# A transformer layer on eight cores: K stacks copied inside SBUF, P times V for two tiles at once, transposed rows one product later, masks of two key blocks in one product

## The chip, the cores and the metric

The kernel runs on the 8 cores of one Trainium2 chip, each with its own half of the queries of one sequence. The time is that of the slowest core, in device microseconds. Cores 0 to 3 are one die, 4 to 7 the other.

## What is computed

A transformer layer of 4 sequences of 1024 tokens, 512 wide, 16 heads of 32: causal attention with a residual and a layer norm, then a gated feed-forward part between Walsh-Hadamard transforms, with a residual and a layer norm. What matters here is the attention:

```
qkv = x @ w_qkv                                   # x: 4 x 1024 x 512
scores = einsum('bqhd,bkhd->bhqk', q / sqrt(32), k)
scores = where(causal_mask, scores, NEG)
attn = softmax(scores, axis=-1)
out = einsum('bhqk,bkhd->bqhd', attn, v) @ w_out
x = layernorm(x + out)
x = layernorm(x + ffn(x))                         # fwht, up and gate, silu, fwht, down
```

## The kernel before, in words

Each core has 512 queries (every second token of its sequence) and all 1024 keys. Nothing passes between cores. Float32 products are made of two float32r parts (high, and the rest), in three passes.

**Projections.** JOBS is the list of products: Q in four blocks of 128 features, K in four blocks for the core's own tokens and four for the others, V in eight blocks of keys. TensorE makes a job, ScalarE copies its high part (job_high, L538), VectorE subtracts it for the low part (job_low, L686). Q and K land in stage_q and stage_k. SP stores each stage in memory (q_parts, k_parts; L403, L407), and load_pair (L366) reads them back as stacks: for a pair of heads, the parts low, high, high stand one under the other in three groups of 32 partitions, so that one product over 96 rows does the three passes. Both loads of a row of a stack are 128 KB (Q) and 256 KB (K), six DMAs per pair of heads. There are places for four pairs (PAIRS); the other four pairs follow in the loop. Row 97 of the K stack is ones, of the Q stack the negative row maximum, which load_max (L373) brings in for each head.

**Row products.** For the softmax the maximum of each query is needed first. ITEMS is the order of five row products per head (row, h, r; L911), a transposed row of maxima (turn, h; L899) and four products for the division (inverse, L902). A product writes one of two banks in turn and VectorE reads it (L743 with a mask, L747 without), so each waits until the one two before it has been read. The turn also waits for the minimum over halves (L751). In the order of before, turn h stands behind the first row product of head h + 1. The first BEFORE items run between the V products, from the third V job on, one behind each three matmuls; the others run in the loop, 9 in four tiles.

**The loop.** Forty tiles, five for each pair of heads (PIECES: one or two key blocks of each of two heads, 1024 columns or 512). For each tile g TensorE does one item, the scores of tile g (L965) with the masks of the diagonal blocks added by a product of the unit matrix and the mask (L969), the other items, and P times V (L983) of tile g - LAG, three behind. ScalarE takes exp (L590) from one of two pairs of banks to one of eight buffers. P times V of a pair of heads adds up in one bank, head 0 in rows 0 to 32 and head 1 in rows 64 to 96; ScalarE copies it out, SP moves it with small DMAs (L387, L389), VectorE divides. Score tile g waits for exp of g - 2, and the first tile of a pair for the maxima of its heads (max_ld).

**Around it.** SP's queue is in order: the input loads, wd_raw 2, the four Q stores, the K stores with pairs 0 and 1 between, a wait for all stores, the row of ones, load_max(0), pairs 2 and 3 with load_max between, then wd_raw 3, 0 and 1 (1 MB each, weights of the down product), wo, and the loop. GpSimd transforms the four parts of the down weights (butterfly, L493 and L498), in the order of QUARTERS; part 2 uses wd_raw 3 as its second buffer. The part from L1004 on (output product, norms, feed-forward) is not touched.

## Time and profile before

| | |
|---|---|
| median of 2 timed runs | 347.57 us (346.12, 349.02) |
| the profiled execution's own time | 344.95 us |
| its span (core 2, the slowest) | 343.2 us |
| the other cores | 334.8 to 342.1 us |
| busy, core 2: TensorE, VectorE, ScalarE, GpSimd | 94%, 42%, 41%, 50% |

PE is TensorE's matmuls, PEld its weight loads, DVE VectorE, ACT ScalarE, POOL GpSimd, SPq the queue from which DMAs are issued. A row of a timeline has the start in us, the length, the engine, the line, the operation, what is written and read, and the count of instructions merged; in brackets the idle time of the engine before it and what ended it. The ends of matmuls are modelled, so costs are read from start to start.

### The profile page before, as it was taken

The numbers are of one execution on the slowest core, as the hardware profiler recorded it, in microseconds if no ns is written. First come the engines' busy times: TensorE is split into PE (matmuls) and PEld (weight loads), VectorE is DVE, ScalarE is ACT, GpSimd is POOL, SyncE is SP. The second block draws the span as 40 slices with busy tenths as digits, with TensorE's granted clock in tenths as the row PEclk, the third lists the DMA queues.
The fourth block names the chain that finished last, engine by engine and source line by source line (L and its number), as shares of the span: only waits on it lengthen the run. The fifth ranks groups of instructions, "written<-read, shape, count | busy, mean of one in ns | idle before, by whom it ended". The sixth has DMA issues, their size and how long they took to land.

```text
span 343.2 us, 4314 instructions; the slowest of 8 cores (334.8 to 343.2 us)
## 1 busy us (share of the span) xinstructions
PE 323.2 (94%) x1593; PEld 237.5 (69%) x1593; DVE 144.5 (42%) x342; ACT 140.2 (41%) x209; POOL 173.1 (50%) x86
## 2 busy tenths in 40 slices
PE   4899998979999899999999899999999999999993
PEld 1688886857455455555576678888888888888882
DVE  0442615756466567565135533333230123222256
ACT  2224521213353455448783746556633251422210
POOL 4515399910999999992050128778653532000000
PEclk9699999995699999999999999999999999999998
DMA  6969969589855165112414002312313110000002
GB/s 53 257 192 227 396 167 300 224 184 286 297 139 134 40 147 143 22 27 114 135 39 122 2 0 67 119 61 79 106 61 122 63 61 0 0 2 0 1 32 92
DMA packets 14893, 38.74 MB, mean 113 GB/s; under 512 B 3652, under 2 KB 3992, under 8 KB 13848
## 3 DMA queue, kind: packets, MB, share of 16 engines
q1 hardware_dynamic: 14872, 38.46, 38.5%
q8 instruction: 13, 0.21, 0.3%
q14 instruction: 8, 0.07, 0.1%
HBM read 29.95 MB, written 7.34 MB: 109 GB/s over the span
## 4 chain that ended last, share of the span: by engine, by line
PE 72%; DMA 12%; DVE 6%; SPq 5%; issue 2%; ACT 2%; POOL 0%; DVEq 0%; POOLq 0%
PE psum L1076 25%; PE psum L1085 10%; PE psum L983 9%; PE psum L911 8%; PE psum L965 6%; PE psum L940 4%; DMA eye<-in_eye 4%; DMA k_stacks<-k_parts 3%; DMA raw<-in_wqkv 2%; PE psum L1043 2%; PE psum L1062 2%; DMA k_parts<-stage_k 2%; SPq L347 2%; PE psum L969 1%; PE psum L902 1%
## 5 line engine op out<-in xcount | busy, mean ns | idle before, releaser
L1076 PE MATMUL psum<-xt,wug_part 128*128 128x512 f32 x384 | 88.7, 389 | 0.1
L1076 PEld LDWEIGHTS psum<-xt,wug_part 128*128 128x128 f32 x384 | 72.0, 188 | 15.6 <-issue 0.5
L513 POOL TENSOR_TENSOR wug_part<-wug_raw,wug_part 128x1024 fp32r<-128x1024 f32 x16 | 38.5, 2406 | 54.6 <-ACT wug_part L583 54.6
L590 ACT ACTIVATE probs<-psum 128x1024 f32<-128x1024 f32 (+1 forms) x40 | 37.6, 939 | 46.8 <-PE psum L969 46.6
L743 DVE CUSTOM_DVE_ANT_0 masked_rows<-psum,row_mask 128x256 f32<-128x256 f32 (+1 forms) x64 | 34.4, 556 | 28.3 <-PE psum L911 27.9
L911 PE MATMUL psum<-k_stacks,q_stacks 96*128 96x512 f32 (+1 forms) x96 | 38.5, 442 | 5.9 <-issue 2.2
L1085 PE MATMUL psum<-wd_hi,h_part 128*128 128x512 f32 x128 | 39.6, 389 | 0.0
L983 PE MATMUL psum<-probs,v_all 128*33 128x512 f32 (+7 forms) x256 | 39.3, 420 | 0.0
L841 DVE SCALAR_TENSOR_TENSOR hidden<-psum,ws_ug,silu 128x512 f32<-128x512 f32 x16 | 12.0, 751 | 58.4 <-PE psum L1076 58.4
L911 PEld LDWEIGHTS psum<-k_stacks,q_stacks 96*128 96x128 f32 x96 | 18.2, 204 | 19.2 <-DVE neg_max L743 6.2
L498 POOL TENSOR_TENSOR wd_raw<-spare 128x1024 f32<-128x1024 f32 x12 | 28.2, 2371 | 0.5
L498 POOL TENSOR_TENSOR spare<-wd_raw 128x1024 f32<-128x1024 f32 x12 | 28.2, 2365 | 0.5
L519 POOL TENSOR_TENSOR rot_part<-wd_raw,rot_part 128x512 fp32r<-128x512 f32 x16 | 20.5, 1310 | 15.2 <-ACT rot_part L640 15.2
L965 PE MATMUL psum<-q_stacks,k_stacks 97*128 97x448 f32 (+7 forms) x128 | 28.0, 333 | 0.0
L965 PEld LDWEIGHTS psum<-q_stacks,k_stacks 97*128 97x128 f32 x128 | 24.2, 207 | 4.7 <-issue 3.0
L1085 PEld LDWEIGHTS psum<-wd_hi,h_part 128*128 128x128 f32 x128 | 24.0, 188 | 5.0
L493 POOL TENSOR_TENSOR wd_raw<-wd_raw,ws_dp 128x2048 f32<-128x2048 f32 x4 | 18.7, 4684 | 15.8 <-DMA wd_raw<-in_wd 15.7
L658 ACT ACTIVATE silu<-psum,ws_ug 128x512 f32<-128x512 f32 x16 | 11.0, 690 | 37.8 <-PE psum L1076 37.8
L747 DVE TENSOR_REDUCE neg_max<-psum 128x1 f32<-128x512 f32 x32 | 21.7, 688 | 10.7 <-PE psum L911 10.7
L940 PE MATMUL psum<-wv_part,x_part 128*128 128x512 f32 x96 | 25.9, 396 | 0.0
L1085 PE MATMUL psum<-wd_lo,h_part 128*128 128x512 f32 x64 | 24.9, 389 | 0.0
L983 PEld LDWEIGHTS psum<-probs,v_all 128*33 128x33 f32 x256 | 11.7, 110 | 18.2 <-issue 15.6
(102 smaller groups left out, 407.4 us busy)
## 6 DMA issues: line engine op xcount, KB each, us to landing
wug_raw<-in_wug SPq DMA_DIRECT2D x16, 512.0 KB, 3.2
k_stacks<-k_parts SPq DMA_DIRECT2D x24, 256.0 KB, 4.5
wd_raw<-in_wd SPq DMA_DIRECT2D x4, 1024.0 KB, 10.2
k_parts<-stage_k SPq DMA_DIRECT2D x4, 1024.0 KB, 8.7
q_stacks<-q_parts SPq DMA_DIRECT2D x24, 128.0 KB, 3.7
raw<-in_wqkv SPq DMA_DIRECT2D x8, 256.0 KB, 8.3
q_parts<-stage_q SPq DMA_DIRECT2D x4, 512.0 KB, 10.8
raw<-in_xt SPq DMA_DIRECT2D x4, 256.0 KB, 8.6
```

Of the source, the lines that this page charges most:

```text
L498: nc.gpsimd.tensor_tensor(dst[:, :, col], src[:, :, 0], src[:, :, 1], op).then_inc(bf_done, 1)
L513: nc.gpsimd.tensor_tensor(wug[f % 3][1], wug_raw[f % 2], words(wug[f % 3][0]), ALU.subtract).then_inc(wug_done, 1)
L519: nc.gpsimd.tensor_tensor(four(rot_part[1][r % 2]), rot_in(r), four(words(rot_part[0][r % 2])), ALU.subtract).then_inc(rot_split, 1)
L590: nc.scalar.activation(probs[g % NP][:, 0:n], bank(2 * (g % 2), n), ACT.Exp, scale=SCALE).then_inc(exp_done, 1)
L743: mm = nc.vector.tensor_tensor_reduce(masked_rows[h % 2][r][:, col:col + w], b[:, col:col + w], row_mask[:, BANK - w:], -1.0, -MASKED, ALU ...
L747: mm = nc.vector.tensor_reduce(out, b[:, col:col + w], AX.X, ALU.max, negate=True)
L911: mm = nc.tensor.matmul(out[:, col:col + w], q[:, t * P:(t + 1) * P], k[:, k0:k0 + w], start=x == 0, stop=x == len(products) - 1)
L940: mm = nc.tensor.matmul(out, x_part[xp][:, k, m, :, :].rearrange("p o g -> p (o g)"), w_part[2][wp][:, k, :], start=x == 0, stop=x == 11)
L965: nc.tensor.matmul(out[:, col:col + w], ks[s][:, h4, kb * P:(kb + 1) * P], qs[s][:, h4, G * kb:QN], start=col % BANK == 0, stop=False)
L983: mm = nc.tensor.matmul(psum[rows, b + q0:b + QN], v_all[:, kb, 2 * pair + one, :], probs[g % NP][:, col:col + w], start=kb == 0, stop=kb ...
L1076: mm = nc.tensor.matmul(bank(banks[f % 2]), wug[f % 3][wp][:, which, k, :], xt[xp][:, k, :], start=x == 0, stop=x == 11)
L1085: mm = nc.tensor.matmul(bank(DOWN_BANKS[t]), h_part[hp][f % 4][:, t * P:(t + 1) * P], wd[wp][:, :, f, :], start=(f == 0 and n == 0), stop= ...
```

## The change

K of pairs 0 to 3 is copied by load_pair_early straight from stage_k 0 and 1 to the stacks, one head a DMA (nine DMAs per pair instead of six); only K blocks 2 and 3 are stored in memory. For that stage_k moves to other places: stage_k 0 and 1 on the raw inputs, so ScalarE waits for GpSimd's four x_part subtractions (xr_done) ahead of job 4. The row of ones is copied first. Parts wd_raw 0 and 1 are loaded right behind, ahead of load_max, and the butterflies run in the order 2, 0, 1, 3. P times V is issued in odd iterations only, for tiles g - 4 and g - 3. The turn stands behind the second row product of the next head, so one more item runs ahead of the loop. The masks of two diagonal blocks in one bank are added by one product of 128 columns, seven in a pair of heads, and two of 64 columns stay single. The buffers masked_rows become single.

```diff
--- before.py
+++ after.py
@@ -45,7 +45,7 @@
     ((0, 0, 4), (256, 1, 4)),
 )
 
-DIAGONALS = [[col for col, _, _ in pieces] for pieces in PIECES]
+DIAGONALS = (((0, 0), (512, 0)), ((0, 448), (512, 448)), ((0, 384), (512, 384)), ((0, 320), (512, 320)), ((0, 256),))
 WO_FROM = NT - 9
 CLOSING = 4
 WIDTH = (1024, 1024, 1024, 1024, 512)
@@ -73,7 +73,7 @@
     for h in range(H):
         for r in range(NR):
             items.append(("row", h, r))
-            if r == 0 and h > 0:
+            if r == 1 and h > 0:
                 items.append(("turn", h - 1, 0))
             if r == 1 and h in (11, 15):
                 items.append(("inverse", (h - 11) // 4, 0))
@@ -89,6 +89,11 @@
 
 def items_end(g):
     return min(LOOPED, BEFORE + 9 * (g + 1) // 4)
+
+
+def times_v_at(g):
+
+    return [t for t in (g - LAG - 1, g - LAG) if t >= 0] if g % 2 else []
 
 
 def items_of(g):
@@ -146,7 +151,7 @@
 
 
 BUTTERFLY = 9
-QUARTERS = (2, 3, 0, 1)
+QUARTERS = (2, 0, 1, 3)
 
 
 STACKS, VR, WR = 0, 12288, 20608
@@ -212,8 +217,8 @@
         w_at = (XR + 22528, XR + 8192, XR + 12288)
         w_part = [[at(f"w{'qkv'[w]}_part{s}", w_at[w] + s * 2048, [KT, D], F32R) for s in range(2)] for w in range(3)]
         stage_q = [at(f"stage_q{m}", VR + m * 1024, [2, QN], F32R) for m in range(KT)]
-        stage_k = [at(f"stage_k{m}", STACKS + 6144 + m * 2048 if m < 3 else XR + 26624, [2, NB, 2, G], F32R)
-                   for m in range(KT)]
+        stage_k_at = (XR + 18432, XR + 20480, XR + 24576, XR + 26624)
+        stage_k = [at(f"stage_k{m}", stage_k_at[m], [2, NB, 2, G], F32R) for m in range(KT)]
         raw = [at(f"raw{s}", XR + 16384 + s * 2048, [KT, D]) for s in range(3)]
         warm = at("warm", WR + 1024, [BANK], BF16)
         const_raw = at("const_raw", WR, [P + G + 2 * P])
@@ -227,8 +232,7 @@
         wo = [at(f"wo{s}", STACKS + s * 2048, [KT, D], F32R) for s in range(2)]
         row_mask = at("row_mask", XR + 22528, [BANK])
 
-        masked_rows = [{r: at(f"masked_rows{s}_{r}", XR + 23040 + (3 * s + n) * BANK, [BANK])
-                        for n, r in enumerate(MASKED_ROWS)} for s in range(2)]
+        masked_rows = {r: at(f"masked_rows{r}", XR + 23040 + n * BANK, [BANK]) for n, r in enumerate(MASKED_ROWS)}
         sum_cols = [at(f"sum_cols{s}", XR + 26112 + s * 16, [QN * KT // P]) for s in range(2)]
 
         x_own = at("x_own", STACKS + 4096, [TT, D])
@@ -267,7 +271,7 @@
         ones_ld = sem("ones_row_ld")
         scales_done = sem("scales_done")
         q_staged = [sem(f"q_staged{m}") for m in range(KT)]
-        k_staged = [sem(f"k_staged{m}") for m in range(KT)]
+        k_staged = [None, None] + [sem(f"k_staged{m}") for m in range(2, KT)]
         qk_ld = [sem(f"qk_ld{s}") for s in range(PAIRS)]
         max_ld = [sem(f"max_ld{s}") for s in range(2)]
         rows_full, rows_read = sem("rows_full"), sem("rows_read")
@@ -367,6 +371,19 @@
                                      dram[part, heads, :].rearrange("(h r) n -> r h n", r=DH)
                                      ).then_inc(qk_ld[pair % PAIRS], 16)
 
+                def load_pair_early(pair, row):
+
+                    slot, h4, m = pair // 2, 2 * (pair % 2), pair // 2
+                    heads = slice(2 * pair * DH, 2 * (pair + 1) * DH)
+                    sp.dma_start(words(qs[slot][row * DH:(row + 1) * DH, h4:h4 + 2, :]),
+                                 q_dram[(0, 0, 1)[row], heads, :].rearrange("(h r) n -> r h n", r=DH)
+                                 ).then_inc(qk_ld[pair], 16)
+                    for one in range(2):
+                        first = (h4 + one) * DH
+                        sp.dma_start(words(ks[slot][row * DH:(row + 1) * DH, h4 + one, :]),
+                                     words(stage_k[m][first:first + DH, (0, 1, 0)[row], :, :, :]
+                                           ).rearrange("r b o g -> r (b o g)")).then_inc(qk_ld[pair], 16)
+
                 def load_max(h):
 
                     sp.wait_ge(rows_read, AT[("turn", h, 0)] + 1)
@@ -402,32 +419,26 @@
                     sp.wait_ge(pj_done, JOBS.index(("q", m, 0)) + 1)
                     sp.dma_start(q_dram[:, m * P:(m + 1) * P, :].rearrange("c p n -> p c n"),
                                  words(stage_q[m])).then_inc(q_staged[m], 16)
-                for m in range(KT):
+                sp.wait_ge(ones_done, 1)
+                sp.dma_start(words(ks[1][3 * DH:3 * DH + 1, :, :]),
+                             words(ks[0][3 * DH:3 * DH + 1, :, :])).then_inc(ones_ld, 16)
+                for m in range(2):
+                    staged_wait(sp, (q_staged[m],))
+                    sp.wait_ge(pj_done, JOBS.index(("k", m, 1)) + 1)
+                    for pair in (2 * m, 2 * m + 1):
+                        for row in range(3):
+                            load_pair_early(pair, row)
+                for m in range(2, KT):
                     sp.wait_ge(pj_done, JOBS.index(("k", m, 1)) + 1)
                     sp.dma_start(k_dram[:, m * P:(m + 1) * P, :].rearrange("c p n -> p c n"),
                                  words(stage_k[m]).rearrange("p c b o g -> p c (b o g)")).then_inc(k_staged[m], 16)
-                    if m == 0:
-                        staged_wait(sp, (q_staged[0], k_staged[0]))
-                        for row in range(3):
-                            load_pair(0, row)
-                    if m == 1:
-                        for row in range(3):
-                            load_pair(1, row)
-                staged_wait(sp, q_staged + k_staged)
-                sp.wait_ge(ones_done, 1)
-                sp.dma_start(words(ks[1][3 * DH:3 * DH + 1, :, :]),
-                             words(ks[0][3 * DH:3 * DH + 1, :, :])).then_inc(ones_ld, 16)
-                load_max(0)
-                for pair in range(2, PAIRS):
-                    load_max(pair - 1)
-                    for row in range(3):
-                        load_pair(pair, row)
-                load_max(PAIRS - 1)
+                for i in range(2):
+                    sp.dma_start(wd_raw[i], io["wd"][i]).then_inc(wd_ld[i], 16)
+                for h in range(PAIRS):
+                    load_max(h)
+                staged_wait(sp, q_staged[2:] + k_staged[2:])
                 sp.wait_ge(bf_done, BUTTERFLY)
                 sp.dma_start(wd_raw[3], io["wd"][3]).then_inc(wd_ld[3], 16)
-                sp.wait_ge(v_done, NB)
-                for i in range(2):
-                    sp.dma_start(wd_raw[i], io["wd"][i]).then_inc(wd_ld[i], 16)
                 sp.wait_ge(consts_done, 1)
                 sp.dma_start(wo_raw, io["wout"]).then_inc(wo_ld, 16)
 
@@ -535,6 +546,8 @@
                     act.wait_ge(pj_full, n + 1)
                     if n == NJ - NB:
                         staged_wait(act, q_staged)
+                    if n == KT:
+                        act.wait_ge(xr_done, KT)
                     out = nc.scalar.copy(job_out(n, 0), job_in(n))
                     out.then_inc(v_done if n >= NJ - NB else pj_hi, 1)
 
@@ -734,14 +747,14 @@
                             dve.wait_ge(max_ld[h % 2], 16 * (h // 2))
                         nc.vector.tensor_copy(neg_row[h % 2][:, :], b[0:TT, 0:P]).then_inc(rows_read, 1)
                         return
-                    if r in MASKED_ROWS and h >= 2:
-                        dve.wait_ge(rows_read, AT[("row", h - 2, r)] + 1)
+                    if r in MASKED_ROWS and h >= 1:
+                        dve.wait_ge(rows_read, AT[("row", h - 1, r)] + 1)
                     for result, col, w, masked in ROWS[r][1]:
                         out = neg[h % 2][:, result:result + 1]
                         if masked:
 
                             mm = nc.vector.tensor_tensor_reduce(
-                                masked_rows[h % 2][r][:, col:col + w], b[:, col:col + w], row_mask[:, BANK - w:], -1.0, -MASKED,
+                                masked_rows[r][:, col:col + w], b[:, col:col + w], row_mask[:, BANK - w:], -1.0, -MASKED,
                                 ALU.add, ALU.min, out)
                         else:
                             mm = nc.vector.tensor_reduce(out, b[:, col:col + w], AX.X, ALU.max, negate=True)
@@ -902,7 +915,7 @@
                         mm = nc.tensor.matmul(out, select[:, :], sums[h % 2], start=True, stop=True)
                     else:
                         if r == 0 and h % 2 == 0:
-                            pe.wait_ge(qk_ld[h // 2 % PAIRS], 96 * (h // (2 * PAIRS) + 1))
+                            pe.wait_ge(qk_ld[h // 2 % PAIRS], 144 + 96 * (h // (2 * PAIRS)))
                         if r == 0 and h == 4:
                             pe.wait_ge(ones_ld, 16)
                         q, k = qs[h // 4 % 2][0:3 * DH, h % 4, :], ks[h // 4 % 2][0:3 * DH, h % 4, :]
@@ -964,10 +977,14 @@
                         w = QN - G * kb
                         nc.tensor.matmul(out[:, col:col + w], ks[s][:, h4, kb * P:(kb + 1) * P], qs[s][:, h4, G * kb:QN],
                                          start=col % BANK == 0, stop=False)
-                    last = {col // BANK: col for col in DIAGONALS[pos]}
-                    for col in DIAGONALS[pos]:
-                        mm = nc.tensor.matmul(out[:, col:col + G], eye[:, :], diagonal[:, :], start=False,
-                                              stop=last[col // BANK] == col)
+                    for first, apart in DIAGONALS[pos]:
+                        if apart:
+                            to = psum[:, (2 * (g % 2)) * BANK + first:(2 * (g % 2)) * BANK + first + 2 * apart]
+                            to = to.rearrange("p (n w) -> p n w", n=2)[:, :, 0:G]
+                            mask = diagonal[:, :].unsqueeze(1).to_broadcast([P, 2, G])
+                        else:
+                            to, mask = out[:, first:first + G], diagonal[:, :]
+                        mm = nc.tensor.matmul(to, eye[:, :], mask, start=False, stop=True)
                     mm.then_inc(s_full, 1)
 
                 def times_v(g):
@@ -992,8 +1009,8 @@
                     scores(g)
                     for n in todo[1:]:
                         row_item(n)
-                    if g >= LAG:
-                        times_v(g - LAG)
+                    for t in times_v_at(g):
+                        times_v(t)
                 row_item(AT[("inverse", 2, 0)])
                 for g in range(NT - LAG, NT):
                     times_v(g)
```

## Rows read from the trace of the kernel before

**Rows 1.** List of cores: span and mean granted TensorE clock.
```profile
core 2: 343.2 us, clock 0.966
core 3: 335.0 us, clock 0.999
```
**Rows 2.** The page, busy time of each engine, core 2 (us, share, instructions).
```profile
PE 323.2 (94%) x1593; PEld 237.5 (69%) x1593; DVE 144.5 (42%) x342; ACT 140.2 (41%) x209; POOL 173.1 (50%) x86
```
**Rows 3.** Windows, core 2: stretch, length, busy by engine, PEclk, DMA share, GB/s.
```profile
79.00:91.00 12.00, 12.00 (x49) 8.24 (x47) 6.61 (x19) 4.33 (x5) 5.69 (x2) 0.50 1.01 318
```
**Rows 4.** Timeline of TensorE, core 2: start, us, what [idle before <-releaser].
```profile
76.94 0.47 PE L911 MATMUL psum<-k_stacks,q_stacks 96*128 96x256 f32 x2 [2.20 <-issue]
...
78.87 1.05 PE L965 MATMUL psum<-q_stacks,k_stacks 97*128 97x512 f32 x2
```
**Rows 5.** Timeline of TensorE, core 3.
```profile
71.70 0.47 PE L911 MATMUL psum<-k_stacks,q_stacks 96*128 96x256 f32 x2
...
73.37 0.64 PE L965 MATMUL psum<-q_stacks,k_stacks 97*128 97x512 f32 x2
```
**Rows 6.** Timeline of the DMA queue SP, core 2.
```profile
69.11 0.44 SPq L366 DMA_DIRECT2D q_stacks<-q_parts  x1
```
**Rows 7.** Chain of waits, core 2: start, us, what.
```profile
39.75 5.89 DMA k_parts<-stage_k
```
**Rows 8.** Windows, core 2, columns as in rows 3.
```profile
59.50:64.00 4.50, 4.50 (x22) 3.70 (x21) 3.10 (x8) 0.77 (x2) 4.42 (x3) 1.00 1.01 399
...
70.00:80.00 10.00, 7.04 (x30) 4.95 (x28) 5.20 (x17) 1.17 (x2) 0.00 (x0) 0.87 1.00 214
82.00:92.00 10.00, 10.00 (x43) 6.33 (x44) 5.39 (x18) 3.67 (x4) 6.69 (x2) 0.54 0.98 351
```
**Rows 9.** Single lines, cores 2, 3, 2, 3: count, ns min/median/max, first and last start.
```profile
L940 PE MATMUL psum<-wv_part,x_part x96: 388/393/476, 45.6 to 74.3; 128*128 128x512 f32 x96
...
L940 PE MATMUL psum<-wv_part,x_part x96: 388/393/476, 44.4 to 71.3; 128*128 128x512 f32 x96
...
L1004 PE MATMUL psum<-wo,o_part x48: 388/389/501, 173.1 to 187.4; 128*128 128x512 f32 x48
...
L1004 PE MATMUL psum<-wo,o_part x48: 388/389/500, 164.7 to 179.3; 128*128 128x512 f32 x48
```
**Rows 10.** The page, DMA issues: queue, count, size of one, us to landing.
```profile
o_half<-o_out SPq DMA_DIRECT2D x16, 64.0 KB, 2.0
```
**Rows 11.** Timelines of ScalarE and GpSimd, core 2.
```profile
26.70 5.07 POOL L481 TENSOR_TENSOR x_part<-raw,x_part 128x512 fp32r<-128x512 f32 x4 [7.12 <-ACT x_part L556]
...
34.24 2.06 ACT L538 CAST stage_k<-psum 128x512 fp32r<-128x512 f32 x4 [4.11 <-PE psum L878]
...
195.71 2.56 POOL L519 TENSOR_TENSOR rot_part<-wd_raw,rot_part 128x512 fp32r<-128x512 f32 x2 [15.15 <-ACT rot_part L640]
```
**Rows 12.** Timeline of TensorE in the loop, core 2.
```profile
133.74 0.29 PE L969 MATMUL psum<-diagonal_mask,eye_bf 128*128 128x64 bf16 x4
133.87 0.48 PE L911 MATMUL psum<-k_stacks,q_stacks 96*128 96x512 f32 x1
134.28 0.63 PE L983 MATMUL psum<-probs,v_all 128*33 128x256 f32 x4
134.84 0.50 PE L911 MATMUL psum<-k_stacks,q_stacks 96*128 96x512 f32 x1
135.17 0.67 PE L965 MATMUL psum<-q_stacks,k_stacks 97*128 97x320 f32 x4
...
143.33 1.06 PE L983 MATMUL psum<-probs,v_all 128*33 128x320 f32 x8
144.32 0.27 PE L899 MATMUL psum<-eye,neg_max 128*4 128x128 f32 x1
```
**Rows 13.** The page's groups; then the list of waits: us, times, longest.
```profile
L747 DVE TENSOR_REDUCE neg_max<-psum 128x1 f32<-128x512 f32 x32 | 21.7, 688 | 10.7 <-PE psum L911 10.7
...
PE psum L899 <- DVE neg_max L751: 0.6, 2, 0.4
```

## The prediction, on record before the changed kernel ran

> **What bounds the kernel now.** Read the list of cores first [rows 1]: the profile is of core 2, 343.2 us long at a mean granted clock of 0.966, while core 3 needs 335.0 us at 0.999. Then the page's busy shares [rows 2]: TensorE is busy 94% of the span. So TensorE sets the end, and time can come from three things only: its stalls, its stretches at the lower clock, and its instructions with the turns between kinds of them. All changed lines lie before the output product (L1004), which on core 2 begins at 173.1 us [rows 9]; the 170.1 us behind it stay.
>
> The windows give a stretch at the lower clock: from 79 to 91 us core 2 runs at 0.50 (1.2 GHz) [rows 3], where core 3 by its mean has hardly any. Ahead of it core 2 paused 2.20 us at 76.94 [rows 4], behind the last V product (74.3 [rows 9]). From the first score product to L1004 core 2 takes 173.1 - 78.9 = 94.2 us, core 3 164.7 - 73.4 = 91.3 [rows 4, 5, 9].
>
> The pause has no releaser beside it ("issue"), but the instruction is the row product (4,0), which by the code waits for the stacks of pair 2. The DMA queue's list [rows 6] shows pair 2 issued from 69.1 us only, behind the stores of all four K blocks and load_max, and from 70 to 80 the DMA engines are full with pairs 2 and 3 (share 1.00) [rows 8]. Pair 0 has a wait of the same kind: its K store takes 39.75 + 5.89 us to land [rows 7] before its loads can be issued.
>
> **The start, worked out.** The 12 K loads of pairs 0 to 3 from memory become 24 copies inside SBUF with no store ahead of them; two of the four K stores go. The four pairs are 36 issues at 0.44 us [rows 6], 16 us of SP, less than the 22 us their data needs, so the data decides. No row prices a copy of this shape. Nearest is the load of the same bytes into the same 32 partitions, 214 GB/s [rows 8]; the cheap end is 399 GB/s, what the K stores reach, and as dear end I take half of 214. The one copy between 32 partitions of SBUF in the trace, o_half, lands in 2.0 us for 64 KB [rows 10], which speaks against the dear end. I take 214, since destination and bytes are the same.
>
> One pair is 3 x (256 + 128) KB = 1.18 MB, so 5.5 us. The first K store landed at 45.64, and 1.05 MB at 399 GB/s [rows 8] are 2.6 us, with some 1.5 for its landing: the Q stores ahead of it are through at 41.5. From there the queue holds four pairs (22.0), two K stores (5.2) and wd_raw 0 and 1, which now stand ahead of load_max, 1.05 MB each at 351 GB/s (6.0): 41.5 + 33.2 = 74.7 us. The maxima of heads 0 and 1, queued behind, land at about 75.7. Pair 0 lands at about 48 and pair 2 at about 59, well ahead of TensorE.
>
> When does TensorE want its first score product? Core 3, which did not wait for data there, takes 71.7 - 44.4 = 27.3 us from its first V product to row product (4,0), and 1.67 more to the scores [rows 5, 9]. Row (4,1) now stands ahead of the transposed row of head 3 and has to be read by VectorE too, 0.69 us and a little [rows 13]: +0.7. Core 2: 45.6 + 27.3 + 2.4 = 75.3 us. Data and TensorE meet at 75.3 to 75.7, where the scores began at 78.9: **-3.2 us**. A pause of 0.4 is small beside 2.20, so I let the clock hold, and 94.2 becomes core 3's 91.3: **-2.9 us**.
>
> What the moves cost besides. stage_k0 now lies on raw1, so ScalarE's copy of job 4 waits for the fourth x_part subtraction; that ends at 26.70 + 5.07 = 31.8 us and the copy starts at 34.24 [rows 11]: nothing, with 2.4 us to spare. With wd_raw 0 and 1 early, GpSimd can start its second butterfly once V is copied, some 10 us sooner; TensorE's work on the result begins only behind GpSimd's subtraction at 195.7, which waited for ScalarE [rows 11]: no gain. Masked_rows single instead of double is read and written by VectorE alone, in order: nothing.
>
> **The loop.** P times V of two tiles now stand together, 18 times. What a block costs by itself: two pieces of 256 columns take 134.28 to 134.84 = 0.56 us, four with 1024 columns take 143.33 to 144.32 = 0.99 [rows 12]. Twice the columns are 0.43 more, so 0.13 is a fixed part of each block. Going in costs too: a row product of 512 columns takes 0.41 us ahead of a block (133.87 to 134.28) and 0.33 ahead of scores (134.84 to 135.17). So 0.21 saved per block; I take 0.20, 18 x 0.20 = 3.6 us. TensorEngine Tiling (Array Packing), Key Properties, of the Trainium skill says that a change of tiling mode drains TensorE, and P times V writes 33 rows at two places; with the 166 ns that TensorE: Matmul & The Clock Gate, Single matmul latency, puts on a product besides its columns, a drain in and one out would be 0.33 us, an estimate, and 18 blocks 6.0. The trace shows 0.21, and it decides.
>
> Against it stands what a block hides. A row product needs the one two before it read. Five of them between two double blocks meet VectorE's pace: about 0.5 + 3 x 0.77 = 2.8 us (0.69 from rows 13 and a read of 0.08), for what TensorE would issue in 2.5 to 2.9. That is nothing to 0.45 us every fourth tile; I take 1.0 in all, so **-2.6 us** (bounds 0 and -3.6).
>
> Transposed rows one product later: the wait for VectorE's minimum has 0.6 us in two pieces in the list of waits [rows 13], and more lies in pauses too short to be listed; the gain is between 0 and 1.5, I take **-0.8**. The row of head h reaches load_max one item later, with tiles of slack. Masks: 16 products of 64 columns a pair become 7 of 128 and 2 of 64; four take 133.74 to 133.87 = 0.13 us [rows 12], 0.033 each, hardly more than their columns: **-0.2**, at most -1.0. ScalarE's exps keep their two banks, and a block of two gives them more time, not less. P times V of tile 9 moves one iteration on, and o_out and the division behind it start some 0.2 us later, once for each of three groups: inside the 1.0.
>
> **Sum**: -3.2 - 2.9 - 2.6 - 0.8 - 0.2 = -9.7 us. The profiled execution took 344.95 us (343.2 and 1.8 around it), so 335.3. The two timed runs stand 1.2 and 4.1 above it; I add the smaller: 336.5.
>
> **The rivals.** *A: the maxima queue behind the weights.* Data (75.7) and TensorE (75.3) nearly meet, with the queue full throughout. If it is 10% slower, the scores begin at 78.9 as before, now waiting for max_ld, and the clock falls as it did behind 2.20 us: only the loop's 3.6 are left, 344.95 + 1.2 - 3.6 = 342.5. For it: 2 MB of weights are put ahead of rows of 2 KB. Against: two stores of 1 MB leave the same queue. Chance 0.2.
>
> *B: the row products starve.* VectorE's pace takes the whole 2.6 of the blocks: 339.1. Chance 0.15.
>
> *C: copies inside SBUF are slow.* At half of 214 GB/s the K part of a pair (0.79 MB, 3.7 us) costs 3.7 more, 14.7 over four pairs; the maxima land at 90.4, 11.5 behind today's first scores, and the clock falls: 344.95 + 1.2 + 11.5 - 3.6 = 354. It turns slower than before from where the scores slip past 78.9 + 3.6 = 82.5, a copy of over 1.46 times the load's time. Against: o_half [rows 10]. Chance 0.1, half of it over 2%.
>
> *D: more than the sum*: copies near 399 GB/s, the 3.6 whole, 1.5 from the transposed rows: 333 or less. Chance 0.1.
>
> **How the numbers follow.** Forecast 0.45, A 0.2, B 0.15, C 0.1, D 0.1. A measurement of this kernel tells 2% (7.0 us, below 340.6) from no change. Forecast and D lie almost whole below that (0.52), B mostly (0.1): faster 0.62, same 0.30, slower 0.08. The range, 331 to 345, holds the forecast, A, B and D, and leaves C and the tails out; the forecast alone spans 333 to 340.
>
> **What would show it.** No pause at row products (0,0) and (4,0); the scores 29.7 us behind the first V product, where core 2 took 33.3; a clock of 1.00 behind them. If not, the queue tells A (full rate, late maxima) from C (under 214 GB/s while pairs load). P times V in blocks of 16 instructions; waits of L911 for VectorE tell B. First score to L1004 near 87.7 us. It fails if the slowest core is set by its first 20 us, the input loads, or if the clock falls without such a pause.

## The result, and the profile after

The changed kernel is **slower**: 355.9 us against 348.1 us on the same chip, a ratio of 1.027 (95% interval 1.022 to 1.033). The prediction said 336.5 us. The profiled execution took 357.1 us. Every ratio here leaves out the executions in which a die was in its slower state, so it can differ a little from the quotient of the medians, which are of all executions, and a kernel with only one execution left has no interval.

The list of cores (span and mean granted clock), to be read beside [rows 1]:

```profile
core 2: 355.3 us, clock 0.945
core 7: 339.0 us, clock 0.982
```

The page's busy times, in the columns of [rows 2]:

```profile
PE 326.3 (92%) x1537; PEld 240.7 (68%) x1537; DVE 144.9 (41%) x342; ACT 140.2 (39%) x209; POOL 173.1 (49%) x86
```

TensorE is busy for 3 us more with 56 instructions fewer, and idle for 9 us more. That points to a new stall and a longer stretch at the lower clock. The timeline of TensorE on core 2 (start, us, what, idle time before and its releaser) has the stall in the middle of the V products:

```profile
70.35 0.87 PE L953 MATMUL psum<-wv_part,x_part 128*128 128x512 f32 x3
78.81 0.79 PE L924 MATMUL psum<-k_stacks,q_stacks 96*128 96x512 f32 x1 [7.60 <-DVE neg_row L748]
...
85.09 1.05 PE L978 MATMUL psum<-q_stacks,k_stacks 97*128 97x512 f32 x2
```

A row product waits for VectorE's L748, the copy of a transposed row of maxima out of the bank. VectorE's own timeline says what that waits for:

```profile
69.43 0.08 DVE L756 DVE_READ_ACCUMULATOR2_ANT neg_max<- 128x1 f32 x1
78.48 0.28 DVE L748 CAST neg_row<-psum 4x128 fp32r<-4x128 f32 x1 [8.96 <-DMA q_stacks<-neg_row]
```

There are two buffers neg_row. The copy of head 2's row goes to the one of head 0, so it waits until load_max(0) has landed. The DMA queue SP of the same core shows where that load stands:

```profile
60.93 1.14 SPq L383 DMA_DIRECT2D k_stacks<-stage_k  x2
62.12 1.13 SPq L433 DMA_DIRECT2D k_parts<-stage_k  x2
63.29 2.48 SPq L436 DMA_DIRECT2D wd_raw<-in_wd  x2
65.82 19.41 SPq L390 DMA_DIRECT2D q_stacks<-neg_row  x4
...
86.22 0.42 SPq L443 DMA_DIRECT2D wo_raw<-in_wout  x1
```

It is issued at about 65.8 us, behind two K stores and wd_raw 0 and 1: 4.2 MB. The windows (columns of [rows 3]) show the DMA engines full until then, and the granted clock at 1.2 GHz from the middle of the pause on:

```profile
62.00:70.00 8.00, 8.00 (x39) 6.45 (x38) 5.81 (x21) 1.67 (x3) 7.65 (x4) 1.00 0.98 271
70.00:78.00 8.00, 1.21 (x6) 0.64 (x4) 0.00 (x0) 0.10 (x1) 0.00 (x0) 0.76 0.89 290
78.00:84.00 6.00, 4.75 (x12) 3.43 (x12) 3.37 (x11) 0.59 (x1) 0.71 (x1) 0.50 0.00 0
84.00:90.00 6.00, 5.76 (x20) 4.51 (x20) 3.67 (x13) 2.05 (x2) 5.92 (x2) 0.50 0.27 95
```

All cores have this pause, 3.2 to 7.6 us long. In the loop the timeline of core 2 has waits that the kernel before had shorter or not at all:

```profile
102.51 0.27 PE L912 MATMUL psum<-eye,neg_max 128*4 128x128 f32 x1 [0.43 <-DVE neg_max L756]
...
107.78 0.47 PE L924 MATMUL psum<-k_stacks,q_stacks 96*128 96x256 f32 x2 [1.55 <-DMA k_stacks<-k_parts]
...
165.26 0.27 PE L912 MATMUL psum<-eye,neg_max 128*4 128x128 f32 x1 [1.07 <-DVE neg_max L764]
```

The second is row product (8,0), which waits for pair 4's stacks. The output product, now L1021, starts at 183.2 us on core 2 where it was 173.1 [rows 9], and needs 172.2 us to the end where it was 170.1; on the other seven cores this part is unchanged (169.8 to 170.0).

All kernels of this study, stage by stage (their changes are told below). Each number is the mean over the eight cores of the profiled execution, with the lowest and highest core. "Start" is from the first V product to the first score product, "loop" from there to the output product. "Low" is the time in the loop in which the trace has the clock at 1.2 GHz, "pauses" the sum of TensorE's idle times over 0.3 us in the loop. The ratio is the timed one, to the kernel before on the same chip. The p_ kernels ran on one chip, the a_ kernels on a second, the c_, d_ and e_ kernels on a third. Each kernel was profiled in one execution, the kernel before in none of these groups, so small differences between groups say little.

| kernel | start | loop | low | pauses | ratio |
|---|---|---|---|---|---|
| before | 33.0 (29.0 to 36.5) | 93.2 (91.3 to 94.2) | 8.4 | 2.2 | |
| changed | 37.4 (34.3 to 39.3) | 98.6 (96.2 to 100.3) | 15.9 | 5.8 | 1.027 |
| p_kdirect | 37.3 (35.0 to 39.0) | 90.6 (90.4 to 90.7) | 0.0 | 2.7 | 0.998 |
| p_pv2 | 31.6 (29.3 to 35.4) | 96.7 (91.9 to 101.2) | 13.9 | 4.1 | 0.998 |
| p_turn | 33.1 (31.1 to 36.4) | 99.0 (97.5 to 99.9) | 16.1 | 5.0 | 1.012 |
| p_masks | 33.0 (31.3 to 35.3) | 94.3 (91.4 to 98.7) | 11.1 | 2.5 | |
| a_wd_behind | 29.5 (29.4 to 30.6) | 99.7 (97.3 to 101.8) | 12.0 | 8.9 | 1.004 |
| a_neg4 | 32.3 (29.4 to 36.7) | 98.1 (95.8 to 100.2) | 15.2 | 5.8 | 1.010 |
| a_turn0 | 39.6 (37.2 to 42.5) | 92.8 (92.2 to 93.1) | 5.1 | 3.9 | 1.003 |
| a_pv1 | 37.7 (36.5 to 39.5) | 95.0 (91.8 to 98.4) | 8.4 | 4.5 | 1.017 |
| c_wd_turn0 | 29.2 (28.8 to 29.8) | 96.8 (91.5 to 99.5) | 9.4 | 6.2 | 1.003 |
| c_wd_turn0_pv1 | 29.2 (28.8 to 30.6) | 95.3 (89.9 to 99.4) | 6.8 | 5.0 | |
| c_wd_b25 | 29.0 (28.5 to 29.5) | 97.6 (92.0 to 100.3) | 11.1 | 6.5 | |
| c_wd_turn0_b26 | 29.8 (29.0 to 32.5) | 99.5 (94.3 to 103.3) | 9.0 | 8.8 | 1.008 |
| d_mid | 30.4 (29.4 to 33.1) | 95.4 (93.0 to 97.4) | 7.2 | 6.1 | 0.992 |
| d_mid_turn0 | 30.9 (29.2 to 35.6) | 92.5 (91.5 to 93.4) | 5.1 | 3.6 | 0.976 |
| d_mid_turn0_pv1 | 30.2 (28.8 to 35.0) | 90.8 (90.4 to 91.6) | 0.8 | 3.0 | 0.972 |
| d_mid_kdirect | 30.9 (29.5 to 35.7) | 91.1 (90.6 to 93.4) | 0.8 | 2.9 | 0.976 |
| e_mid_b25 | 29.5 (28.6 to 29.8) | 91.8 (90.4 to 95.3) | 3.8 | 4.0 | 0.989 |
| e_mid_turn0_b26 | 31.2 (29.6 to 34.6) | 95.6 (94.0 to 99.4) | 6.8 | 5.3 | 1.003 |

The changed kernel loses 4.4 us in the start and 5.4 in the loop, by the means. In the p_, c_ and e_ traces some cores also ran for stretches at a granted clock of 0.81, in the start and behind the loop but never in it. So the loop column compares best; the part behind the loop took 172.9 to 174.1 us on cores 0 to 3 of p_kdirect, against 170.0 to 170.2 on its other four.

### The profile page after: what moved, and what is told of

Read it like the earlier page. It is cut to its first block, busy times and chain, and to the rows that moved or that the text cites. A ratio compares the mean times of both kernels' runs of the same rounds, so it can differ in the third digit from the quotient of the medians.

```text
span 355.3 us, 4215 instructions; the slowest of 8 cores (339.0 to 355.3 us)
## 1 busy us (share of the span) xinstructions
PE 326.3 (92%) x1537; PEld 240.7 (68%) x1537; DVE 144.9 (41%) x342; ACT 140.2 (39%) x209; POOL 173.1 (49%) x86
## 4 chain that ended last, share of the span: by engine, by line
PE 76%; DMA 10%; DVE 6%; ACT 3%; issue 3%; SPq 2%; DVEq 0%; ACTq 0%
PE psum L1093 25%; PE psum L1102 10%; PE psum L1000 7%; PE psum L891 7%; PE psum L924 6%; PE psum L953 5%; PE psum L978 4%; DMA q_stacks<-neg_row 4%; PE psum L950 3%; DMA raw<-in_wqkv 2%; PE psum L1060 2%; PE psum L1079 2%; DMA o_half<-o_out 2%; DVE masked_rows L756 1%; PE psum L915 1%
## 5 line engine op out<-in xcount | busy, mean ns | idle before, releaser
L1102 PE MATMUL psum<-wd_hi,h_part 128*128 128x512 f32 x128 | 39.5, 389 | 0.0
L1000 PE MATMUL psum<-probs,v_all 128*33 128x512 f32 (+7 forms) x256 | 37.9, 436 | 0.0
L509 POOL TENSOR_TENSOR wd_raw<-spare 128x1024 f32<-128x1024 f32 x12 | 28.6, 2405 | 0.5
L953 PE MATMUL psum<-wv_part,x_part 128*128 128x512 f32 x96 | 27.1, 410 | 0.0
L1000 PEld LDWEIGHTS psum<-probs,v_all 128*33 128x33 f32 x256 | 13.3, 115 | 19.7 <-issue 16.5
```

Of the source, the lines that this page charges most:

```text
L509: nc.gpsimd.tensor_tensor(dst[:, :, col], src[:, :, 0], src[:, :, 1], op).then_inc(bf_done, 1)
L953: mm = nc.tensor.matmul(out, x_part[xp][:, k, m, :, :].rearrange("p o g -> p (o g)"), w_part[2][wp][:, k, :], start=x == 0, stop=x == 11)
L1000: mm = nc.tensor.matmul(psum[rows, b + q0:b + QN], v_all[:, kb, 2 * pair + one, :], probs[g % NP][:, col:col + w], start=kb == 0, stop=kb ...
L1102: mm = nc.tensor.matmul(bank(DOWN_BANKS[t]), h_part[hp][f % 4][:, t * P:(t + 1) * P], wd[wp][:, :, f, :], start=(f == 0 and n == 0), stop= ...
```

## The experiments

**Each part of the change alone**, added to the kernel before. p_kdirect has the K stacks from SBUF with all moves it needs, wd_raw 0 and 1 ahead of load_max included.

p_kdirect: 

> The kernel before with the start alone changed (K copied inside SBUF, stages moved, wd_raw 0 and 1 ahead of the maxima, masked_rows single); loop, row order and masks as before. Theory 1, the maxima wait behind the weights and VectorE's copy of the transposed row of head 2 waits for the first of them: TensorE pauses 5 to 8 us among the V products, the scores begin 2 to 6 us later than before and the time is 3 to 8 us above before (351 to 356). Theory 2, the start is a gain and all of the loss lies in the loop: no such pause, time 3 us or more below before.

p_pv2: 

> The kernel before with P times V for two tiles at once alone. Theory of the prediction: 0.2 us saved 18 times, less 1.0 for VectorE's pace, so 2.6 us below before (345.5), first score product to L1004 about 88.7 us on a core at the high clock all along. Rival: without a block between tiles the row products wait for VectorE, and o_out of tile 9's pair comes later; first score to L1004 2 to 5 us longer than the 91.3 of before, time 2 to 5 us above before.

p_turn: 

> The kernel before with the transposed row one product later alone. Prediction: 0.8 us below before (0 to 1.5). Rival: the transposed row now waits for VectorE's read of the first row product of the next head (two masked halves), and with one more item ahead of the loop row product (8,0) comes one tile earlier and meets the loads of pair 4: 0 to 3 us above before.

p_masks: 

> The kernel before with the masks of two key blocks in one product alone. Prediction: 0.2 us below before, within the noise; at most 1.0. Rival: products of 128 columns into two strips cost more than two of 64 (over 0.07 us from start to start against 2 x 0.033), 0.2 to 1 us above before.

Measured: p_kdirect 0.998 (0.994 to 1.002), p_pv2 0.998 (0.993 to 1.002), p_turn 1.012 (1.001 to 1.022); p_masks has no interval (353.3 us beside 353.8). None shows its forecast gain (the 0.2 us of the masks would not be seen), and the transposed row seems to cost, on two executions. p_kdirect has the pause that theory 1 expected, 3.3 to 8.3 us on every core, but not the loss of 3 to 8 us: the start is as long as in the changed kernel, and the loop is the shortest of all, 90.4 to 90.7 us with no time at the lower clock. p_pv2's loop, 96.7 us, is as long as its rival had it at most (91.3 and 2 to 5 more), but its time did not rise by 2 to 5 us.

**One suspect at a time, taken out of the changed kernel.** a_wd_behind:

```diff
-                for i in range(2):
-                    sp.dma_start(wd_raw[i], io["wd"][i]).then_inc(wd_ld[i], 16)
                 for h in range(PAIRS):
                     load_max(h)
+                for i in range(2):
+                    sp.dma_start(wd_raw[i], io["wd"][i]).then_inc(wd_ld[i], 16)
```

> The changed kernel with one move undone: the loads of wd_raw 0 and 1 stand behind load_max(0) to load_max(3) in SP's list instead of ahead of them. Theory M (VectorE's copy of the transposed row of head 2 waits for the maxima of head 0, which queue behind 2.1 MB of weights, and TensorE stands still inside the V products): the rows' transfers are issued about 2.5 us sooner and have no weights ahead of them, the pause of 7.6 us on core 2 inside the V products shrinks to under 2 us, V products to first scores take 29 to 31 us instead of 33 to 39, and the time falls by 3 to 7 us against the changed kernel: a ratio of 1.007 to 1.018 to the kernel before. Rival Q (the queue is full of pair loads anyway and the weights add little): pause over 4 us, ratio over 1.02.

a_neg4 has four buffers neg_row and four semaphores max_ld (`h % 4` for `h % 2`, and `if h >= 4` ahead of VectorE's wait):

> The changed kernel with four buffers for the transposed rows and four semaphores for their transfers, so that VectorE's copy of head 2's row waits for nothing; the order of the transfers stays. Theory M: no pause at a row product inside the V products; the scores of pair 0 still wait for the maxima of heads 0 and 1, which land at about 78, so a pause of 1 to 3 us may stand ahead of the first scores instead; time 3 to 6 us below the changed kernel, ratio 1.010 to 1.018. Rival Q (the wait only moves, the end of the start is set by the transfers): first scores at the same time as in the changed kernel (83 to 87 us), ratio within 0.005 of 1.027.

a_turn0 (`if r == 0 and h > 0` in row_items):

> The changed kernel with the transposed row back behind row product (h,0). Theory T (the later turn costs time: 61 items before the loop reach one row product less far, the wait of row product (8,0) for pair 4's stacks and the turns' waits for a masked read come of it): loop from first score to wo product 3 to 6 us shorter than 96 to 100 us, pauses in the loop back under 4.8 us, time 3 to 5 us below the changed kernel, ratio 1.012 to 1.018. Rival S (the loop is longer because of the lower clock that the start leaves behind, not because of the turns): loop 95 us or more and ratio 1.023 or more.

a_pv1 (`if g >= LAG: times_v(g - LAG)`):

> The changed kernel with P times V of one tile at a time. Theory of the prediction: two tiles at once save 0.1 to 0.2 us a block, so taking it away costs 1 to 3.6 us, ratio 1.030 to 1.037. Rival B (the row products between double blocks starve and meet the later turn): it gives back 1 to 3 us, ratio 1.018 to 1.024, with pauses in the loop back under 4.8 us. The run of that part alone showed 0.998, so no difference at all is likely: 1.025 to 1.03.

Measured: a_wd_behind 1.004 (1.000 to 1.009), a_neg4 1.010 (1.005 to 1.015), a_turn0 1.003 (0.998 to 1.007), a_pv1 1.017 (1.009 to 1.026). Theory M stands: with the weights behind the maxima the start is 29.4 us on seven of eight cores, and the time fell by a little more than it had said (1.007 to 1.018). In a_neg4 VectorE waits no more, and on core 5 the same transfer stops the first score product instead:

```profile
76.24 1.19 PE L979 MATMUL psum<-q_stacks,k_stacks 97*128 97x512 f32 x2 [6.94 <-DMA q_stacks<-neg_row]
```

Six of the eight cores wait 1.9 to 6.9 us there, two not at all. So the stall is the late maxima, whoever meets them first. Theory T stands too: the loop of a_turn0 is 5.8 us shorter by the mean, although VectorE's wait in the start has grown to between 6.5 and 11.4 us. a_pv1 came out below all its forecasts: with P times V of one tile the loop is 3.6 us shorter by the mean, so the double blocks cost time in the changed kernel (the intervals 1.009 to 1.026 and 1.022 to 1.033 still touch). But a_wd_behind's loop is longer, not shorter. Its core 4 has this in TensorE's timeline and in the DMA queue:

```profile
97.90 0.77 PE L924 MATMUL psum<-k_stacks,q_stacks 96*128 96x256 f32 x2 [4.86 <-DMA k_stacks<-k_parts]
...
74.67 0.92 SPq L438 DMA_DIRECT2D wd_raw<-in_wd  x2
76.19 0.34 SPq L441 DMA_DIRECT2D wd_raw<-in_wd  x1
76.57 1.54 SPq L443 DMA_DIRECT2D wo_raw<-in_wout  x1
...
83.65 0.44 SPq L370 DMA_DIRECT2D q_stacks<-q_parts  x1
```

Four weights of 1 MB each now stand right ahead of pair 4's loads, and row product (8,0) waits 4.86 us for these.

**Both moves undone.** c_wd_turn0, c_wd_turn0_pv1 (P times V of one tile), c_wd_b25 and c_wd_turn0_b26 (explained with the last pair below):

> The changed kernel with both moves undone at once: wd_raw 0 and 1 loaded behind load_max(0) to load_max(3), and the transposed row back behind row product (h,0). What is left of the change: K stacks from SBUF, P times V of two tiles, masks. If the two faults found by the single moves (3% less, 2.4% less against the changed kernel) stand apart, V products to scores take about 28.7 us on every core (29.4 less one row product of 0.7), the loop 91.5 to 93 us, the profiled execution of the slowest core 337 to 341 us, ratio 0.978 to 0.990: faster than both kernels. Rival: both moves give back the same time (the lower clock is one budget, which is spent somewhere anyway): ratio 1.000 to 1.005.

> As c_wd_turn0, with P times V of one tile at a time. If two tiles at once are worth what the prediction took (2.6 us), this is slower than c_wd_turn0 by 0.4 to 1%. If they are worth nothing, as the run of that part alone showed (0.998), the two agree within 0.3%; if their pauses cost more than the blocks save, this one is the faster.

> The changed kernel with wd_raw 0 and 1 behind the maxima, the transposed row still behind row product (h,1), but only 25 row items ahead of the first scores instead of 26, so that row product (8,0) stands in tile 10 again and not in tile 9. Theory P (the later turn costs time because it brings one more item ahead of the loop, so that (8,0) comes before pair 4's stacks have landed): the pause at (8,0) goes from 1.7 to 4.9 us to under 1, loop 93 to 95 us, ratio 0.985 to 0.995. Rival O (it is the order itself: the turn's wait for VectorE's minimum of (h,1) and the masked read): pauses and clock stay, loop over 96 us, ratio within 0.005 of 1.004.

> The other half of the square: wd_raw behind the maxima, the transposed row behind (h,0) as before, but 26 row items ahead of the first scores. Theory P: (8,0) in tile 9 waits 1.5 to 4.9 us again, the loop takes 96 us or more, ratio within 0.005 of 1.004. Rival O: loop 91.5 to 93.5 us, as c_wd_turn0.

Measured: c_wd_turn0 1.003 (0.998 to 1.007). The two gains did not add, as the rival said. c_wd_turn0_b26 is at 1.008 (1.004 to 1.013); c_wd_turn0_pv1 (347.9 us beside 351.0) and c_wd_b25 (349.6) have no interval. The start is what was forecast, 28.8 us on cores 4 to 7 without a pause over 0.5. The loop gives it back: (8,0) waits 1.6 to 3.3 us on six of the eight cores. Not all of the loss is that wait: core 4 has none there and a loop of 99.0 us, with waits of 1.3 and 2.6 us for VectorE, and core 3 waits 1.6 us and has the shortest loop, 91.5. Core 7, TensorE and then windows:

```profile
98.17 0.48 PE L924 MATMUL psum<-k_stacks,q_stacks 96*128 96x256 f32 x2 [3.10 <-DMA k_stacks<-k_parts]
...
66.00:70.00 4.00, 4.00 (x20) 3.25 (x19) 2.78 (x11) 0.59 (x1) 3.19 (x2) 1.00 0.31 117
70.00:74.00 4.00, 3.40 (x15) 2.48 (x15) 3.21 (x10) 0.58 (x1) 0.00 (x0) 1.00 0.00 1
...
82.00:86.00 4.00, 3.57 (x25) 1.86 (x26) 1.91 (x11) 1.32 (x2) 3.92 (x2) 1.00 1.01 281
...
98.00:102.00 4.00, 3.83 (x16) 2.85 (x16) 1.75 (x7) 1.42 (x2) 3.92 (x3) 0.58 0.05 11
```

The DMA engines stand idle from 68 to 75 us, while load_max(2) and (3) wait for their rows at the head of the queue, and then they are full while pair 4 is wanted. Behind the pause the clock falls to 1.2 GHz. That led to the next kernels.

**The weights where the DMA engines are idle.** d_mid is the changed kernel with this one move; d_mid_turn0 has the transposed row back behind (h,0) as well, d_mid_turn0_pv1 also P times V of one tile, and d_mid_kdirect the masks of before too, so that only the K stacks are left of the change:

```diff
-                for i in range(2):
-                    sp.dma_start(wd_raw[i], io["wd"][i]).then_inc(wd_ld[i], 16)
-                for h in range(PAIRS):
+                for h in range(2):
+                    load_max(h)
+                for i in range(2):
+                    sp.dma_start(wd_raw[i], io["wd"][i]).then_inc(wd_ld[i], 16)
+                for h in range(2, PAIRS):
                     load_max(h)
```

> The changed kernel with wd_raw 0 and 1 between load_max(1) and load_max(2), and the transposed row behind (h,0) as before. Theory W (each place of the 2.1 MB of weights collides with what is queued behind it; in the 8 us in which the DMA engines are idle they cost nothing): V products to scores stay at 28.8 us, the wait of row product (8,0) for pair 4 falls from 1.6 to 3.9 us to under 1.5, the low clock in the loop from 7 to 14 us to under 7, the loop takes 91 to 94 us, ratio 0.982 to 0.993. Rival (the gain comes back through the lower clock wherever the weights are): ratio 0.998 to 1.005.

> As d_mid_turn0, with P times V of one tile at a time. If a block of two is worth what the prediction took, 0.4 to 1% slower than d_mid_turn0; if it is worth nothing net, within 0.3% of it; if the waits of its row products cost more than it saves, faster.

> The changed kernel with one line moved: wd_raw 0 and 1 between load_max(1) and load_max(2). The transposed row stays behind (h,1). Theory: the start is mended as in d_mid_turn0 (29.4 us from V products to scores), and the loop keeps what the later row costs: 1.5 to 4 us over d_mid_turn0, ratio 0.990 to 1.002.

> The first part of the change alone (K stacks from SBUF, with the moves that it needs; P times V, transposed rows and masks as before), with wd_raw 0 and 1 between load_max(1) and load_max(2). It differs from d_mid_turn0_pv1 by the masks alone, which the prediction put at 0.2 us: within 0.3% of it. Theory W: V products to scores 28.8 us, loop 90.5 to 93 us, ratio 0.982 to 0.993. Rival: 0.998 to 1.005, as this part was with the weights ahead of the maxima (0.998).

Measured: d_mid_turn0 0.976 (0.970 to 0.982), d_mid_turn0_pv1 0.972 (0.966 to 0.978), d_mid 0.992 (0.987 to 0.996), d_mid_kdirect 0.976 (0.967 to 0.985). Theory W stands, with more gain than its 0.982 to 0.993, and **both kernels are beaten**, the one before by up to 2.8%. d_mid_turn0 differs from c_wd_turn0 by the place of the weights alone, and the mean loop falls from 96.8 to 92.5 us. d_mid_turn0 on core 7, queue and windows:

```profile
62.78 2.29 SPq L390 DMA_DIRECT2D q_stacks<-neg_row  x2
65.12 2.32 SPq L438 DMA_DIRECT2D wd_raw<-in_wd  x2
71.06 4.93 SPq L390 DMA_DIRECT2D q_stacks<-neg_row  x2
...
66.00:70.00 4.00, 4.00 (x20) 3.22 (x19) 2.32 (x8) 0.98 (x2) 3.87 (x2) 1.00 1.04 326
70.00:74.00 4.00, 3.34 (x15) 2.39 (x14) 2.77 (x6) 0.11 (x1) 0.00 (x0) 1.00 0.99 315
...
82.00:90.00 8.00, 7.30 (x49) 4.45 (x45) 5.09 (x17) 3.14 (x4) 7.84 (x4) 1.00 0.55 170
```

The weights fill the hole, and pair 4 meets a queue that is half empty; no core waits over 0.3 us at (8,0). What is left of the start fault is VectorE's wait for load_max(0) behind the pair copies and K stores: none on two cores, 0.7 to 1.8 us on five, 4.4 us on core 5.

What a double block is worth, on core 4 over the same twelve tiles at full clock. First d_mid_turn0 (six double blocks), then d_mid_turn0_pv1 (twelve single ones), windows:

```profile
79.80:108.20 28.40, 26.24 (x170) 15.21 (x169) 17.13 (x57) 13.10 (x16) 28.01 (x12) 1.00 0.40 101
```

```profile
77.50:105.90 28.40, 26.45 (x170) 14.68 (x169) 17.42 (x57) 13.09 (x16) 28.01 (x12) 1.00 0.45 113
```

Both take 28.40 us. The blocks themselves did get cheaper. From start to start a double block of twice 1024 columns takes 1.85 us in the first kernel, and a single one 0.98 in the second:

```profile
96.42 1.92 PE L1002 MATMUL psum<-probs,v_all 128*33 128x384 f32 x16
98.27 0.50 PE L926 MATMUL psum<-k_stacks,q_stacks 96*128 96x512 f32 x1
...
94.66 1.06 PE L1002 MATMUL psum<-probs,v_all 128*33 128x320 f32 x8
95.64 0.50 PE L926 MATMUL psum<-k_stacks,q_stacks 96*128 96x512 f32 x1
```

Over the twelve tiles the P times V products take 10.31 us from start to start against 11.13, so 0.14 saved per double block. None of it is left at the end: the saving turns into waits, partly in pauses (2.16 us against 1.95), partly in gaps too short to be listed. The listed waits for VectorE sum to 2.4 us in the first kernel and 1.3 in the second. And the double block has a price elsewhere. The same core of d_mid_turn0:

```profile
115.21 1.09 PE L917 MATMUL psum<-sums,select 4*128 4x512 f32 x2 [1.05 <-DMA sums<-sum_cols]
```

In the other kernel a block of P times V of 1.05 us stands at 111.08 ahead of that product (113.02) and covers the transfer of the sums. In the double order this block comes behind it, so all eight cores wait 0.7 to 1.5 us there. Every core of d_mid_turn0 has 3.4 to 6.8 us of its loop at 1.2 GHz, on seven of them from 0.1 to 3 us behind this wait on, where six of the eight cores of d_mid_turn0_pv1 have none. In the timed runs the two can't be told apart (0.976 and 0.972, intervals that overlap). In the table the loop with double blocks is the longer one in all four pairs: p_pv2 against before by 3.5 us, the changed kernel against a_pv1 by 3.6, and by 1.5 and 1.7 in the c_ and d_ pairs.

**What of the later transposed row costs.** The count of items ahead of the loop is written `BEFORE = AT[("turn", PAIRS - 1, 0)] + 1`. With the turn one place later it goes from 25 to 26 by itself, and (8,0) from tile 10 to tile 9. e_mid_b25 takes the `+ 1` from d_mid, so the transposed row of head 3 is the first item of the loop; e_mid_turn0_b26 has `+ 2` in d_mid_turn0.

> d_mid (weights between load_max(1) and load_max(2), transposed row behind (h,1)) with 25 row items ahead of the first scores instead of 26. Theory P (the place of (8,0) is what costs): its wait of 1.5 to 2.3 us goes, the loop falls from 93 to 97.4 us to 91.5 to 93.5, ratio 0.975 to 0.981. Rival O (the order itself costs): loop over 93 us on most cores, ratio 0.987 to 0.993. If both have a share, between.

> d_mid_turn0 (the same base, transposed row behind (h,0)) with 26 row items ahead of the first scores instead of 25. Theory P: row product (8,0) in tile 9 waits 1.5 us or more on every core, the last transposed row 1.07 us instead of 0.4, loop 93.5 to 97 us, ratio 0.987 to 0.993. Rival O: loop 91.5 to 93.4 us as in d_mid_turn0, ratio 0.974 to 0.979.

Measured: 0.989 (0.959 to 1.018) and 1.003 (0.993 to 1.013). Theory P had forecast 0.975 to 0.981 and 0.987 to 0.993, and both came out slower, the first where rival O had it (0.987 to 0.993). The count tells clearly with the turn behind (h,0) (0.976 against 1.003, intervals apart); with the turn behind (h,1) the timed ratios (0.989 against 0.992) do not show it. The loops show more:

| mean loop (lowest to highest core) | 25 items ahead | 26 items ahead |
|---|---|---|
| turn behind (h,0) | 92.5 (91.5 to 93.4) | 95.6 (94.0 to 99.4) |
| turn behind (h,1) | 91.8 (90.4 to 95.3) | 95.4 (93.0 to 97.4) |

By the means it is the count, 3.1 and 3.6 us, and hardly the order (0.7 and 0.2 us in its favour, within the spread of the cores). These are four single executions, and by the slowest cores the picture is less clean: the count costs 6.0 and 2.1 us, the order 1.9 more or 2.0 less. So the count as the cause rests on the means of the loops and on one of two timed pairs; what the order is worth stays open. Theory P named the likely cause but not its whole working. On core 5 of e_mid_turn0_b26 the list of waits of TensorE (us, times, longest) has two waits for K stacks of together 2.0 us, and 1.6 at transposed rows, the last of them 1.07:

```profile
PE psum L926 <- DMA k_stacks<-k_parts: 2.0, 2, 1.0
PE psum L914 <- DVE neg_max L766: 1.6, 4, 1.1
```

(8,0) waits 0.5 to 1.0 us there, not the 1.5 expected; the last turn 1.07 on every core. The pauses differ by 1.3 us and the time at the lower clock by 3.0, which is about 1.5 us of work: some 3 of the 3.8 us between the two new kernels. Which of these waits the clock follows stays open. With the weights right ahead of pair 4 the same square showed less (96.8 and 97.6 us with 25 items, 99.5 and 99.7 with 26), and c_wd_b25 missed its forecast of 93 to 95: (8,0) still waited there for pair 4 in tile 10, 4.1 us on core 7.

## Why the prediction was wrong

**K stacks from SBUF: the mechanism held, the gain was real, the price of its neighbour was missed.** Alone of the four parts and with the weights in the hole, this part is worth 2.4% of 349.7 us, 8.5 us (interval 5.3 to 11.6), where the prediction had 3.2 + 2.9 = 6.1. The means of start and loop show 4.2 us of it (33.0 to 30.9 and 93.2 to 91.1), on two chips; where the rest lies no trace shows, and no run had the kernel before with its weights moved alone. The start was forecast as 27.3 + 2.4 = 29.7 us from the first V product to the scores, with the later turn; a_wd_behind takes 29.4. The clock then held where the loop had no long wait of its own: seven of eight cores of d_mid_kdirect have no time at 1.2 GHz in the loop, while a_wd_behind has 12.0 us of it, with (8,0) waiting 1.7 to 4.9 us. The prediction let the clock hold by the pause in the start alone.

**The step that failed is the move of wd_raw 0 and 1 past load_max.** The prediction counted the 6.0 us of their transfer and let the maxima land at 75.7 us, in time for the scores. It asked only when TensorE wants the maxima. VectorE wants them from 69.5 us on, 6 us before that: its copy of head 2's row waits for load_max(0) to free the buffer, and every later row product, and the V products between them, stand behind that copy. Head 0's maxima landed just before 78.5, nearly 3 us after the forecast as well. Taking this one move back brought the changed kernel from 1.027 to 1.004, and to 0.992 with the weights in the hole. Rival A had the place, two weights ahead of rows of 2 KB, and the lower clock behind the pause, but TensorE's scores as the waiter, so it put the scores at 78.9 and the time at 342.5; core 2's scores began at 85.1.

**SP's issues.** Taken as 0.44 us each [rows 6], 16 us in all. The copies inside SBUF cost 0.57 and the Q loads between them 0.58, so 36 take from 39.2 to 62.1, 22.9 us. That is by chance what the data was to need (22.0), so the term was right for a wrong reason: the issues stood back to back while the DMA engines moved 202 GB/s at a share of 0.80, so SP, not the data, seems to have set the pace. No run tests this apart; that full queues held SP's issues up is not excluded. This is the window of core 2 after:

```profile
45.00:62.00 17.00, 17.00 (x79) 13.91 (x78) 8.07 (x22) 2.94 (x5) 16.63 (x8) 1.00 0.80 202
```

Rival C (slow copies) fell: a copy of 128 KB lands in 3.0 us, as a Q load of the same size does:

```profile
q_stacks<-q_parts SPq DMA_DIRECT2D x24, 128.0 KB, 3.0
k_stacks<-stage_k SPq DMA_DIRECT2D x24, 128.0 KB, 3.0
```

**P times V, -2.6 us: nothing gained.** The blocks saved 0.14 us each, near the 0.13 of the fixed part, but rival B's waits took all of it, where the prediction let 1.0 of 3.6 be lost. The drain that TensorEngine Tiling (Array Packing), Key Properties, of the Trainium skill describes was put by the prediction's estimate at 0.33 us a block, 2.0 us over those six blocks; 0.82 us is what their starts show saved, without the change from row products into a block. The step "o_out and the division behind it start some 0.2 us later" missed that the block of P times V also covered the transfer of the sums.

**Transposed rows, -0.8 us: +2.9 in the mean loop of d_mid against d_mid_turn0, +5.8 in the changed kernel's against a_turn0's.** What the order itself is worth, the runs do not show. What the prediction left out is that one more item ahead of the loop moves all later row products forward against the transfers they wait for. It said "tiles of slack" of load_max and did not ask it of (8,0).

**Masks, -0.2**: 0.3 us between the loops of the two kernels that differ by these alone (91.1 and 90.8), less than the spread of the cores, so the runs neither show nor exclude the forecast size. The part behind the output product did not change on seven cores, as said. ScalarE's copy of job 4 starts at 34.39 us where it started at 34.24 [rows 11], so the wait for GpSimd costs nothing, as said. GpSimd's butterflies of the early weights began at 83.3 us on core 2 where they had begun at 85.2, not 10 us sooner, since the copy of V that they wait for was late itself; no gain was counted on it.

**The size of the whole.** The loop's 5.4 us are 3.6 more of pauses, and 7.5 more at the lower clock (about 3.7 us of work, an estimate at half speed), less about 1.9 that is left over and may be what the instructions gained. The prediction had the pauses and the clock the other way about.

## What to carry to other kernels

Before a transfer is moved ahead of a small one, list everyone who waits for the small one, the engine that wants its source buffer back included: the earliest of them sets the price. Put bulk loads where the windows show the DMA engines idle: with the same 2.1 MB ahead of the maxima, the ratios are 1.027 and 0.998 (the changed kernel and p_kdirect), and with it in the hole 0.992 and 0.976; ahead of pair 4 it cost c_wd_turn0 2.7% against d_mid_turn0. A block of work between two products can be what hides a wait: ask what covers each transfer before work is merged. When an item in an ordered list moves, look for constants that are worked out from its place.

## What the runs showed of the hardware

A DMA from SBUF to SBUF takes 0.57 us of SP's queue to issue here, where a load from memory takes 0.44, and the loads issued between such copies took 0.58, falling back to 0.44 in the loop. Gains did not add here: two that were worth 2.3% and 2.4% against the changed kernel alone (a_wd_behind, a_turn0) were worth 2.4% together (c_wd_turn0). p_kdirect, with a pause of 3.3 to 8.3 us in the start, had a loop without a moment at 1.2 GHz, while c_wd_turn0, without a pause over 0.5 us in the start, fell to 1.2 GHz in the loop on seven of eight cores, on five of these first behind a wait of 2.5 to 3.3 us for K stacks. A stall is priced right only with the clock behind it, and a gain in one stage has to be sought again in the next.
